# A routed FFN on sorted tokens in fp32 in place of a dense FFN in split precision

### What does this kernel compute?

```python
x = x + ga * attention(h1)                       # h1: modulated layernorm of x
h = layernorm(x) * (1 + cb) + sb
topk_idx, topk_weight = _gate(h)                 # 4 of 16 experts, from 2 of 4 groups
combine = einsum('nke,nk->ne', onehot(topk_idx), topk_weight)
g = einsum('nh,ehm->enm', h, w_gate)             # 256 -> 128, each expert
u = einsum('nh,ehm->enm', h, w_up)
y_e = einsum('enm,emh->enh', silu(g) * u, w_down)
y = einsum('ne,enh->nh', combine, y_e)
shared = dot(silu(dot(h, sw_gate)) * dot(h, sw_up), sw_down)   # width 256
x = x + gb * (y + shared)
```

### What does the change do?

Tokens of a pair of sequences are counted and ranked by expert, and each token's row is scattered to a DRAM buffer four times, in the order of its experts, each expert's rows starting at a multiple of 128. A step loads two tiles of 128 rows, transposes them, multiplies them by the weights of each tile's own expert, whose column offset is loaded from a table into a register, and stores the result rows in DRAM. 24 steps always run for a pair (48 tiles). When a pair is done, GpSimd gathers each token's four rows, weighs and sums them, and adds the gated sum to the output in DRAM. The shared expert stays with its sequence, in four steps, and goes into the residual before the store. An iteration has 16 slots: 4 shared steps and up to 12 routed ones; the routed steps lag, so three iterations without attention follow the last sequence. All FFN matmuls are plain fp32, the weights are kept unsplit, and all loops are unrolled.

```diff
-            with pe.Fori(1, NB - 1) as b:
-                iteration(b)
-            iteration(NB - 1, last=True)
+            for b in range(ITERS):            # ITERS = NB + 3
+                iteration(b)
...
-            def gate(f, e, turned=False):
...
-                for c in range(CT):
-                    mm = split_mm(G[:, :], wgu_hi[:, e, 0, c, :], wgu_lo[:, e, 0, c, :],
-                                  h_hi[:, c, :], h_lo[:, c, :], c == 0, c == CT - 1)
-                mm.then_inc(s_g, 1)
+            def gate_up(b, e):
+                n, (kind, k) = STEP[b, e], step_at(b, e)
...
+                    pe.wait_ge(s_fd, 2 * n)
+                if kind == "shared":
...
+                else:
+                    p, s = divmod(k, PAIR_STEPS)
+                    pe.wait_ge(s_rp, ROUTE_OPS * p + EXPERTS_KNOWN)
+                    weights_at[n] = [pe.value_load(te[0:1, p % 2, 2 * s + t:2 * s + t + 1], min_val=2 * WSLOT,
+                                                   max_val=(SLOTS - 1) * WSLOT) for t in range(2)]
+                    pe.wait_ge(s_te, k + 1)
+                    tokens = [[hT[k % 2][:, c, t * P:(t + 1) * P] for c in range(CT)] for t in range(2)]
+                for t in range(2):
+                    for c in range(CT):
+                        mm = pe.matmul(GU[:, t * C:(t + 1) * C], tokens[t][c],
+                                       w_s[:, bass.ds(weights_at[n][t] + c * C, C)],
+                                       start=(c == 0), stop=(c == CT - 1))
+                mm.then_inc(s_gu, 1)
...
+            def turn_tokens(b, e, r):
...
+                for c in range(CT):
+                    for t in range(2):
+                        mm = pe.transpose(T[:, c * C + t * P:c * C + (t + 1) * P],
+                                          hin[r % HIN][:, t, c * P:(c + 1) * P], ident[:, :])
...
+            def turn_inner(b, e):
...
+                for t in range(2):
+                    mm = pe.transpose(I[:, t * P:(t + 1) * P], ff[n % 2][:, t, :], ident[:, :])
...
+            def down(b, e):
...
+                for t in range(2):
+                    for m in terms:
+                        mm = pe.matmul(Y[:, t * C:(t + 1) * C], inT[m % 2][:, t * P:(t + 1) * P],
+                                       w_s[:, bass.ds(weights_at[m][t] + 2 * C, C)], start=(m == terms[0]),
+                                       stop=(m == n))
...
+            def scatter(p, units):
...
+                for j in units:
+                    at = bass.IndirectOffsetOnAxis(ap=idx[:, p % 2, j:j + 1], axis=0)
+                    pool.indirect_dma_start(hs[p % 2], at, rows[:, j // TOPK, :], None).then_inc(s_sc[p % 2], 16)
+            def gather(p, g):
...
+                for t in range(TT):
+                    j = (TT * half + t) * TOPK + k
+                    at = bass.IndirectOffsetOnAxis(ap=idx[:, p % 2, j:j + 1], axis=0)
+                    pool.indirect_dma_start(gat[:, g % 2, t, :], None, ys[p % 2], at).then_inc(s_gt[g % 2], 16)
```

More of the change, by code:

```diff
@@ L35 @@
 BF16 = mybir.dt.bfloat16
+I32 = mybir.dt.int32
+U32 = mybir.dt.uint32
 ALU = mybir.AluOpType
@@ L66 @@
 MODS = 14
+ROW_S, ROW_G, ROW_GATE, ROW_HALF = range(4)
+POS = 16
+WSLOT = 3 * C
 PAIRS = H * TT // 2
-RING = PAIRS + 2
 TILES = H * TT
@@ L79, with step_at, position_before, step_before @@
 STACK_DMAS = 2 * GROUPS
-SHARED = SLOTS - E
-MAX_SLOTS = range(1, 8)
-EXP_GROUPS = {8: 4, 9: 3, 10: 3, 11: 3, 12: 3}
+VW = HD + 1
+MAX_SLOTS = range(0, 6)
+OWN = (2, 1, 1, 1, 1, 2)
 FOLDED = 4
-FOLD_SLOTS = MAX_SLOTS[:-1]
-ROWS_SLOT = MAX_SLOTS[-1] + 1
 FOLD_STEPS = 5
[L87 to L94, removed]
+EXP_GROUPS = {6: 4, 7: 3, 8: 3, 9: 3, 10: 3}
+ROWS_SLOT = (4, 7)
+LN1_STATS, LN1_ROWS, LN1_TURN, LN1_SPLIT = 6, 7, (8, 9), 10
+TAIL = 11
+BASE_SLOT = (2, 4)
+RANK_SLOT = 1
+IDX_SLOT, TE_SLOT, WK_SLOT = 1, 2, 3
+NPAIR = NB // 2
+PT = 2 * TT
+TILE_MAX = 48
+PAIR_STEPS = TILE_MAX // 2
+SHARED_POS = 4
+ROUTED_POS = POS - SHARED_POS
+LAG = 6
+HIN, YST = 3, 3
+GATHERS = PT * TOPK
+GROUPS_G = 2 * TOPK
+HALF_OPS = 2 * TOPK
+GATHER_OPS = 2 * HALF_OPS
+ROUTE_OPS = 23
+ZERO_DMAS = 8
+WEIGHT_DMAS = 6
+def step_at(b, e):
+    if e < SHARED_POS:
+        return ("shared", SHARED_POS * (b - 1) + e) if 1 <= b <= NB else None
+    r = ROUTED_POS * (b - 2) + e - SHARED_POS - LAG
+    return ("routed", r) if 0 <= r < PAIR_STEPS * NPAIR else None
+ITERS = NB + 3
+ORDER = [(b, e) for b in range(ITERS) for e in range(POS) if step_at(b, e)]
+STEP = {be: n for n, be in enumerate(ORDER)}
+ROUTED_STEP = {step_at(*be)[1]: n for n, be in enumerate(ORDER) if step_at(*be)[0] == "routed"}
+def position_before(b, e):
+    return (b, e - 1) if e else (b - 1, POS - 1)
+def step_before(b, e):
+    return step_at(*position_before(b, e))
+def routed_next(b, e):
+    step = step_at(b, e + 1) if e + 1 < POS else None
+    return step[1] if step and step[0] == "routed" else None
+def routed_done(b, e):
+    return sum(step_at(*be)[0] == "routed" for be in ORDER if be < (b, e))
+def halves_done(b, e):
+    return sum(step_at(*be)[0] == "shared" and step_at(*be)[1] % 2 for be in ORDER if be < (b, e))
+def on_vector(b, e):
+    return e in EXP_GROUPS or b >= NB
+def build(nc, x, cT, wmod, wqkv, qkb, vb, pw, pb, gk, gb, wffn, cosT, sinT, ident_in, tri_in, order_in, counts_in,
+          out):
     ctx = ExitStack()
@@ L153, in build @@
         rv = sb("rv", [P, TT, E])
-        cd = nc.dram_tensor("combine_rows", [E, N], F32, kind="Internal").ap()
+        hin = [sb(f"hin{i}", [P, 2, C]) for i in range(HIN)]
+        hT = [sb(f"hT{i}", [P, CT, C]) for i in range(2)]
+        ff = [sb(f"ff{i}", [P, 2, M]) for i in range(2)]
+        inT = [sb(f"inT{i}", [P, 2 * P]) for i in range(2)]
+        yst = [sb(f"yst{i}", [P, 2, C]) for i in range(YST)]
+        tmp = sb("tmp", [P, 2, C])
+        rows = sb("rows", [P, PT, C])
+        mod_g, mod_s, gate_half = sb("mod_g", [P, C]), sb("mod_s", [P, C]), sb("gate_half", [P, C])
@@ L288, in build @@
         for e in MAX_SLOTS:
[L289 to L305, removed]
-        ring_act, ring_dve = by_act.count(True), by_act.count(False)
[L307 to L320, removed]
+            own = list(range(start, start + OWN[e]))
+            start += OWN[e]
+            folded[e] = list(range(start, start + FOLDED))
+            start += FOLDED
+            ring_of[e] = [folded[e][0], own[0], folded[e][1]] + own[1:] + folded[e][2:]
+        assert start == PAIRS
+        ring = [k for items in ring_of.values() for k in items]
+        ring_at = {k: i for i, k in enumerate(ring)}
+        by_act = [any(k in pairs for pairs in folded.values()) for k in ring]
+        nth = [by_act[:i + 1].count(by_act[i]) for i in range(PAIRS)]
+        ring_act, ring_dve = by_act.count(True), by_act.count(False)
+        steps_of_folds = FOLD_STEPS * len(MAX_SLOTS)
         groups_of = {}
@@ L326, in build, with stores_of @@
         assert start == GRP
-        rows_slot = [next(e for e in ring_of if ("rows", k) in ring_of[e]) for k in range(2)]
+        RANKS_COPIED, SLOTS_KNOWN, EXPERTS_KNOWN = 1, 16, 20
+        def stores_of(i, r):
+            return len(range(i, r, YST))
         block = ctx.enter_context(nc.Block())
@@ L333, in _ @@
         def _(sp):
[L334 to L343, removed]
             def shift_rows(b, half):
-                sp.wait_ge(s_rd, ring_dve * b + nth[ring_at[("rows", half)]])
+                sp.wait_ge(s_mc, 2 * b + half + 1)
                 for part in range(SHIFT_ROWS):
@@ L406, in combine_rows @@
[L406 to L417, removed]
@@ new lines, in store, with load_weights, write_zeros @@
+                sp.wait_ge(s_bs, 4 * f + 4)
+                sp.dma_start(out_t[f], xa[:, :, :]).then_inc(s_out, 16)
+            def load_weights(chunks):
+                n = SLOTS * WSLOT // WEIGHT_DMAS
+                for i in chunks:
+                    sp.dma_start(w_s[:, i * n:(i + 1) * n], wffn[:, i * n:(i + 1) * n]).then_inc(s_wf, 16)
+            def write_zeros():
+                n = 2 * TILE_MAX // ZERO_DMAS
+                for i in range(ZERO_DMAS):
+                    half, j = divmod(i, ZERO_DMAS // 2)
+                    dst = hs[half].rearrange("(j t p) c -> j p t c", p=P, t=n)[j]
+                    sp.dma_start(dst, zeros.unsqueeze(1).broadcast_to([P, n, C])).then_inc(s_zero, 16)
@@ new lines, in gathers, with iteration @@
+            def gathers(p, g):
+                if g < GROUPS_G:
+                    gather(p, g)
+                if g:
+                    weigh(p, g - 1)
+            def iteration(b):
+                attends, more = b < NB, b + 1 < NB
+                scatters = {2: range(0, 6), 3: range(6, 12), 4: range(12, 18), 5: range(18, 24), 6: range(24, 28),
+                            7: range(28, 32)} if b % 2 == 0 and 2 <= b <= NB else {}
+                gathered = range(GROUPS_G + 1) if b % 2 and b >= 5 else ()
+                for e in range(POS):
+                    if more and e == LN1_ROWS:
```

(239 more changed lines are left out.)

879 lines of the change are left out of this document (475 added, 404 removed).

### What did one profiled run look like?

The page is one execution under the profiler, slowest core; times in us unless marked ns, Lnnn a source line. Parts: engine busy times, 40 slices in busy tenths (PEclk is TensorE's granted clock), DMA queues, the critical chain, the costliest instruction groups (busy, mean ns, idle before and its releaser), DMA issues.

```text
span 2647.5 us, 39130 instructions
## 1 busy us (share of the span) xinstructions
PE 2373.3 (90%) x10992; PEld 1122.0 (42%) x10992; DVE 1568.4 (59%) x2970; ACT 1441.8 (54%) x2326; POOL 966.7 (37%) x776
## 2 busy tenths in 40 slices
PE   4576989989898998989999898998989899898998
PEld 3123344444444444344444434444443444444444
DVE  4445566574756657465665656666575665747442
ACT  0554636556563655646465564646656365565632
POOL 1333243433434343243433324343332434334245
PEclk8598999999999999999999999999999999999999
DMA  4433151331615133151522415142151513315111
GB/s 107 96 80 89 37 103 49 77 81 44 112 36 96 57 68 90 35 120 31 93 65 58 101 34 112 40 87 73 44 112 37 108 44 76 81 41 107 39 50 48
DMA packets 104981, 189.22 MB, mean 71 GB/s; under 512 B 14064, under 2 KB 63472, under 8 KB 101744
## 3 DMA queue, kind: packets, MB, share of 16 engines
q1 hardware_dynamic: 104816, 187.73, 31.6%
HBM read 144.69 MB, written 34.08 MB: 68 GB/s over the span
## 4 chain that ended last, share of the span: by engine, by line
PE 38%; issue 23%; DVE 13%; POOL 10%; DMA 10%; ACT 4%; SPq 2%; POOLq 0%; DVEq 0%; ACTq 0%
PE S L821 7%; PE S L807 7%; DVE pt L1050 6%; POOL ff L488 4%; DMA part_rows<-pt 4%; DMA ks<-part_rows 3%; PE S L783 3%; POOL pt L504 2%; PE G L728 2%; PE G L726 2%; POOL in_lo L495 2%; PE G L727 2%; DVE ff L1013 2%; PE Y L726 2%; PE Y L728 2%
## 5 line engine op out<-in xcount | busy, mean ns | idle before, releaser
L495 POOL TENSOR_TENSOR in_lo<-ff,in_hi 128x512 fp32r<-128x512 f32 x288 | 376.3, 1307 | 879.8 <-ACT in_hi L576 879.8
L598 ACT ACTIVATE pt<-S 128x512 f32<-128x512 f32 x1024 | 546.6, 600 | 163.9 <-PE S L807 149.1
L1013 DVE SCALAR_TENSOR_TENSOR ff<-ff,G 128x512 f32<-128x512 f32 x288 | 196.9, 684 | 529.9 <-ACT ff L570 511.7
L488 POOL TENSOR_TENSOR ff<-ff,cb 128x512 f32<-128x512 f32 x256 | 328.5, 1283 | 440.1 <-DVE ff L1013 440.1
L587 ACT ACTIVATE pt<-S 128x1024 bf16<-128x1024 f32 x384 | 391.6, 1021 | 175.6 <-PE S L783 118.4
L783 PE MATMUL S<-ks,qs 96*128 96x512 bf16 x1024 | 312.3, 405 | 105.3 <-DMA ks<-part_rows 74.9
L726 PE MATMUL G<-h_hi,wgu_hi 128*128 128x512 f32 x576 | 338.9, 588 | 31.8 <-DVE h_lo L1133 31.8
L726 PE MATMUL U<-h_hi,wgu_hi 128*128 128x512 f32 x576 | 349.4, 607 | 4.7 <-DVE ff L1019 4.7
L726 PE MATMUL Y<-in_hi,wd_hi 128*128 128x512 f32 x576 | 335.6, 583 | 3.1 <-POOL in_lo L495 3.1
L807 PE MATMUL S<-qs,ks 98*128 98x512 bf16 x1024 | 311.2, 384 | 15.3 <-ACT pt L598 14.0
L1050 DVE TENSOR_TENSOR pt<-pt 128x2048 bf16<-128x2048 bf16 (+3 forms) x384 | 314.9, 820 | 9.9
(11 more groups left out here) (141 smaller groups left out, 3129.1 us busy)
## 6 DMA issues: line engine op xcount, KB each, us to landing
cb<-combine_rows SPq DMA_DIRECT2D x256, 256.0 KB, 3.2
part_rows<-pt SPq DMA_DIRECT2D x64, 384.0 KB, 5.8
qs<-part_rows SPq DMA_DIRECT2D x96, 256.0 KB, 9.9
ks<-part_rows SPq DMA_DIRECT2D x96, 256.0 KB, 8.8
xa<-x SPq DMA_DIRECT2D x32, 512.0 KB, 4.5
x<-xa SPq DMA_DIRECT2D x16, 512.0 KB, 2.9
out<-x SPq DMA_DIRECT2D x16, 512.0 KB, 4.7
x<-wffn SPq DMA_DIRECT2D x9, 384.0 KB, 3.6
```

The lines of the kernel that those rows point to most:

```text
L488: pool.tensor_tensor(ff[:, e % 2, :], ff[:, e % 2, :], cb[:, x % 3, :], ALU.mult).then_inc(s_fp, 1)
L495: pool.tensor_tensor(in_lo[:, e % 2, :], ff[:, e % 2, :], in_hi[:, e % 2, :].bitcast(F32), ALU.subtract).then_inc(s_fp, 1)
L598: act.activation(pt[:, g % 2, j, :], S[s % 3], ACT.Exp, scale=SM_SCALE).then_inc(s_ex, 1)
L1013: dve.scalar_tensor_tensor(ff[:, e % 2, :], ff[:, e % 2, :], 1.0, G[:, :], ALU.add, ALU.mult).then_inc(s_fd, 1)
```

### How long did it take before?

| what | value |
| --- | --- |
| time, median of 3 | 2652.19 us (2650.71 to 2654.88) |
| profiled execution, and its span | 2649.37 us, 2647.5 us |
| TensorE (PE) matmul busy | 2373.3 us (90%) |
| VectorE (DVE) busy | 1568.4 us (59%) |
| ScalarE (ACT) busy | 1441.8 us (54%) |
| GpSimd (POOL) busy | 966.7 us (37%) |
| mean DMA rate | 71 GB/s |

### What was predicted before the run?

It took TensorE's work to bound the period in large part, beside attention's own chain of maxima, exponentials, rope and stacking transfers. 215 start + 15 x 133 + 216 end = 2426 us, predicted as 2430 us, range 2270 to 2630.

### What happened to the run time?

New time over old: 1.0986, so slower.

The kernel takes 2913.85 us (2908.54 to 2920.57) against 2652.6 us: a ratio of 1.0986, 95% interval 1.0961 to 1.1011. It is 261 us slower; 2430 us was forecast, 222 faster.

The account below looks back on a forecast made before the run.

Parts of the forecast that it names:

- a period would be 23 us shorter: In the loop, TensorE relieved by some 23 us per sequence; period expected at 133 us, 23 less than 155.7.
- 215 us of start: Before the 15 periods: a start of 215 us, where the kernel before took 234 us.
- an end of 216: Behind the loop: about 146 us of steps without attention, then a last gather of about 70 us.
- a routed step is 3.7 us of TensorE: In the new FFN: six fp32 matmuls over 256 columns per routed step, 0.47 us each; transposes 0.14 us each.
- the unlikely case: Whole kernel: the changed kernel being slower, chance 0.19, against 0.78 for faster and 0.03 for the same.
- The rival that had this stall: Loop: attention chain hides the relief, weight-offset loads stall TensorE each step; period 152 us, total 2710 us; slower given 0.19.
- with slack: GpSimd in the loop: loses wide elementwise passes, gains scatters, gathers and weighting, with slack for them; no size given.
- 146 us of lone steps and 70 us of gather: Behind the loop: about 34 steps without attention at some 4.3 us each, then a last gather of about 70 us.
- the 23% of issue time: In the chain of waits: issue time, about 36 us a period, part of it register work for waits; loops now unrolled.

### Why was the prediction wrong?

**The main cause.** The change moved FFN work from beside attention to behind it, and made what stayed beside attention no shorter. After the last attention product the kernel before needs 125.8 us and the changed one 307.4, 182 us more: routed steps run alone at 4.9 us each, and then a gather of 90.3 us has GpSimd to itself. Against that stand 62 us saved in the first three iterations, where the routed work is missing. The full periods grew from 156.5 to 166.8 us on average, through two costs that were each taken away: register loads ahead of each step (2798.2 us with the loads issued one step earlier, ratio 1.0532 in place of 1.0986) and GpSimd's weighting beside VectorE's folds (2841.9 us with it cut to 4 of 256 columns in five iterations, ratio 1.0695). With fixed weight columns in place of the loads and this weighting cut as well the kernel took 2713.5 us, still 2.0% slower, with full periods of 153.8 us and an end of 285.9. There the end is 160 us longer than before and the whole span only 65: the end is enough by itself. No run took the end away.

**That a period would be 23 us shorter because TensorE is relieved by 23 us.** This is the step that failed. The forecast was 215 us of start, 15 periods of 133 and an end of 216. Cut in the same way, at the stores of the residual, the kernel took 241, 15 times 161.9 and 249, so 433 of the 493 us missed lie in the periods. The relief itself was there: with the loads and the weighting taken out TensorE's busy time in a full period was 123.1 us, 22.1 less than the 145.2 of before. The period was 2.7 us shorter. Of the 22 us 12 came out of the tail, which stayed at 51.5 us where it had been 52.1, because it ends with the transfer of the next k: TensorE waited 3.6 us for it on average in the kernel before and 15.9 in this one. In the maxima 6.7 us less work gave 2.5, and among the exponentials 3.6 us less gave nothing. Attention with no FFN beside it takes 124.2 us in the first iteration, so 133 left the FFN 9 us of its own. The prediction saw that attention has a chain of its own and then took the whole relief off the period all the same. Where TensorE's own work ends last, relief does pay: with bf16 in place of fp32 in the FFN matmuls (one run, 2668.0 us, loads and weighting kept) the exponentials of one iteration fell from 60.9 to 51.2 us and the full period to 150.8. That run, the loads and the weighting taken together were not tried, so how near 133 a period can come stays open.

**That a routed step is 3.7 us of TensorE (six matmuls at 0.47 us, six transposes at 0.14).** Right in kind: its matmuls and transposes take 4.06 us. But the dense slots of the kernel before, alone behind the loop, came every 4.37 us, so a slot of one kind replaces a slot of the other at nearly the same price, and a sequence has 16 in place of 18: 256 sorted rows in plain fp32 cost nearly what 512 rows cost in three split products, since a plain fp32 matmul of 512 columns takes 0.94 us and a split one 0.245. Skipping the experts that a token didn't choose was mostly paid back in fp32 and in tiles that always run.

**That loading offsets would stall TensorE only in the unlikely case.** It did: two loads (302 ns median each) with their address and bounds operations held the queue for 1.31 us (median) in each of 192 steps. A lone step fell from 4.9 to 4.04 us with fixed columns. The rival that had this stall was priced at 2710 us, from a period of 152 and an end of 216; the measured period of 161.9 and end of 249 are both more. That 2713.5 us with periods of 153.8 were measured without the loads comes near its number by luck: its other half, that attention's chain hides the relief, is what holds there. The Trainium skill, "DMA: Bandwidth & Descriptors", section "Latency and other measured facts", gives a floor of some 600 ns for a `tensor_load`; this trace has a median of 302 ns and a least of 293, so the measurement decides, and it is the row of operations, not one load, that holds the queue for more than a microsecond.

**That GpSimd gains work "with slack".** It is busy for 38% of the span, and its slack says nothing of what it does to a neighbour. While it weighs rows, single folds on VectorE take 2.0 us more (up to 3.24 us in place of 1.22 in one iteration), and the stage of maxima in five iterations with a gather takes 57 us on average in place of 44. The Trainium skill, "SBUF — State Buffer", section "Who interferes with whom", says that a VectorE instruction with two SBUF inputs contends with a GpSimd instruction that reads SBUF. The folds are of that kind, and the trace agrees: with the arithmetic cut to 4 of 256 columns and all gathers kept, the longest fold of that iteration is 1.22 us again.

**That the end takes 146 us of lone steps and 70 us of gather.** The mechanism was right and both terms were too small: a step takes 4.9 us, not 4.3, of which 0.9 is the loads; between the last two pairs TensorE stands still for 11.5 us until the last scatter has landed and its rows are loaded; and the gather takes 90.3 us, all on GpSimd in turn: 32 indirect transfers of about 0.96 us each with 0.30 us behind each, 34 us of arithmetic, and waits for what was gathered.

**That unrolling would give back some of the 23% of issue time.** Not tried by itself. The first attention period fell from 150.1 to 124.2 us, but the splitting of the weights left that period too, and attention was spread over 16 slots in place of 18.

### What carries over to other kernels?

Relief of the busiest engine shortens a period only in the stages where that engine's own work ends last, so take it off stage by stage, and price what a delayed pipeline leaves behind the loop as full time, nothing hidden. Load registers for a step while a queue of matmuls is still ahead of the sequencer. An engine's idle share doesn't make work on it free if that work slows a neighbour.

### What did the runs show of the hardware?

- Two register loads on TensorE's queue, with address and bounds operations, stop its issue for 1.31 us (median of 192). The same instructions, issued while the gate and up matmuls of the step before are still under way, take 1.26 us and cost nothing that these runs resolve (2798.2 against 2795.0 us).
- A bf16 fold on VectorE is lengthened by about 2.0 us beside GpSimd arithmetic over 128x1024 fp32, whatever its width: in one iteration 128x2048 from 1.22 to 3.24 us, 128x1024 from 0.69 to 2.71, 128x512 from 0.42 to 2.44. GpSimd is held up as well: an addition takes 2.34 us alone and up to 3.35 beside VectorE.
- Less work on TensorE went with a lower granted clock: 0.60 to 0.64 in lone steps with bf16 FFN matmuls, 1.00 in most with fp32. A step whose six FFN matmuls went from fp32 to bf16 was only 1.0 us shorter (4.9 to 3.94).
